# Constant matmuls ahead of TensorE's waits in a four-stage transformer kernel

### Which function is being tuned?

```python
x = x + tanh(g_xattn[0]) * L0_xattn(layernorm(x), ctx)   # stage one: local attention, layer norm, 1024-wide FFN
x = x + tanh(g_ffn[0])   * L0_ffn(layernorm(x))          # shared FFN (stage one), experts (stage two)
x = x + tanh(g_xattn[1]) * L1_xattn(layernorm(x), ctx)   # stage three: 3 iterations of slot attention:
#   sn = rmsnorm(slots); scores = (sn @ Wq.T) @ k_proj.T; attn = softmax over slots, then normalized
#   updates = attn @ v_proj; slots = gru_cell(updates, slots)
x = x + tanh(g_ffn[1])   * L1_ffn(layernorm(x))          # stage four: router (in stage three) and experts
```

### Which lines change?

A helper, `spin`, writes constant ones times constant ones (bf16, 128 by 128 weights and 512 columns) into a PSUM bank that is free at that point; nothing reads what it writes, and the next step that uses the bank starts it anew. Some 20 places call it with a fixed count ahead of a wait. At some of them TensorE first waits for an earlier event: that the bank is free, or that the wait to come is about to end.

```diff
--- before.py
+++ after.py
@@ -1425,6 +1425,12 @@
                         ins = pe.transpose(bank(h, k + c)[:, j * P:(j + 1) * P], src[:, j, c * P:(c + 1) * P], ident[:])
                 ins.then_inc(sem(name), 1)
 
+            def spin(free, n):
+
+                for _ in range(n):
+                    pe.matmul(free.rearrange("p (a b) -> p a b", b=P), ones_bf[:], ones_bf[:].unsqueeze(1).to_broadcast([P, TT, P]),
+                              start=True, stop=True)
+
             def parts(t, *at):
                 return tuple(t[(slice(None), i) + at] for i in two)
 
@@ -1452,15 +1458,25 @@
                 pe.matmul(bank(h, 1)[:, 0:TT * E], ones_bf[:], rbf[h][:, 1].rearrange("p j e -> p (j e)"), start=False, stop=True)\
                   .then_inc(sem("rank_ps"), 1)
 
+            def idle_bank(n, q):
+
+                pe.wait_ge(sem("slot_lo1"), split_count(n, 0))
+                if q:
+                    pe.wait_ge(sem("r_out"), C * q)
+                return bank(1, 2)
+
             pe.wait_ge(sem("pool_c"), 11)
             for stage, n, h in stages_a("pe"):
                 if stage == "turn":
+                    if n == 1:
+                        spin(bank(0, 3), 9)
                     pe.wait_ge(sem("emb"), n + 1)
                     if n >= 2:
                         pe.wait_ge(sem("dest"), n - 1)
                     turn(h, 0, EMB[h], "inT_ps")
                 elif stage == "qk":
                     if n == 0:
+                        spin(bank(0, 3), 10)
                         after(pe, "w3_split")
                     if n == 1:
                         after(pe, "ewT")
@@ -1504,6 +1520,9 @@
                             ins = pe.matmul(bank(h, b + c), w[:, j, c * P:(c + 1) * P], EWT[:, j], start=j == 0, stop=j == TT - 1)
                     ins.then_inc(sem(f"{stage}_ps"), 1)
                 elif stage == "attn":
+                    if h == 0:
+                        pe.wait_ge(sem("ekv"), n + 2)
+                        spin(bank(1, 0), 8)
                     pe.wait_ge(sem("yT"), n + 1)
                     if n == 0:
                         pe.wait_ge(sem("wplain_in"), 48)
@@ -1515,6 +1534,7 @@
                     pe.wait_ge(sem("r_norm"), n + 1)
                     turn(h, 2, S2[h], "aT_ps")
                 elif stage == "hid":
+                    spin(bank(h, 0), 10)
                     pe.wait_ge(sem("aT_lo"), C * (n + 1))
                     for m in range(HC):
                         if m >= 4:
@@ -1529,8 +1549,11 @@
                             ins = pe.matmul(token_banks(h, 0)[:, j], HB[h][:, m, j * P:(j + 1) * P], W2[:, m], start=m == 0, stop=m == HC - 1)
                     ins.then_inc(sem("ffn_ps"), 1)
                 elif stage == "xnT":
+                    if h == 1:
+                        spin(bank(h, 2), 10)
                     turn_xn(0, n, h, "xn")
                 elif stage == "logits":
+                    spin(bank(h, 0), (6, 4)[h])
                     logits(0, n, h)
                 elif stage == "lt":
                     logits_by_token(0, n, h)
@@ -1542,6 +1565,8 @@
                             ins = product(pe, bank(h, 2 + f % 2), parts(WS1, c, slice(f * P, (f + 1) * P)), parts(RT[h], c), c == 0, c == C - 1)
                         ins.then_inc(sem("sh_ps"), 1)
                 elif stage == "rank":
+                    if h == 0:
+                        spin(bank(1, 0), 10)
                     ranks(0, n, h)
                 elif stage == "table":
                     table_pe(pe, 0)
@@ -1572,6 +1597,12 @@
                         after(pe, "wih_lo")
                     else:
                         pe.wait_ge(sem("xnT_lo"), B + n - 1)
+                    if n == 0:
+                        spin(bank(0, 2), 16)
+                        pe.wait_ge(sem("rows0"), 16 * 2 * TT)
+                        spin(bank(0, 2), 8)
+                    elif n == 1:
+                        spin(bank(1, 2), 12)
                     pe.wait_ge(sem("slot0"), n + 1)
                     turn(h, 2, slots_in(n, h), "aT_ps")
                 elif stage == "ctxT":
@@ -1581,21 +1612,37 @@
                     turn(h, 0, context_in(n, h)[1], "inT_ps")
                 elif stage == "kk":
                     after(pe, "gt_lo")
+                    if n == 0:
+                        spin(bank(1, 3), 8)
+                    elif n == 2:
+                        spin(bank(1, 2), 11)
+                    elif n == 3:
+                        pe.wait_ge(sem("slot_lo0"), split_count(2, 0))
+                        spin(bank(0, 2), 11)
                     pe.wait_ge(sem("inT_lo"), B + n + 1)
                     for c in range(C):
                         for c2 in range(C):
                             ins = product(pe, bank(h, c), parts(GT, c2, slice(c * P, (c + 1) * P)), parts(RT[h], c2), c2 == 0, c2 == C - 1)
                     ins.then_inc(sem("kk_ps"), 1)
                 elif stage == "ss":
+                    if h == 1:
+                        spin(idle_bank(n, q - 1), 2)
                     pe.wait_ge(sem("slot_sq"), q + 1)
                     for j in range(TT):
                         for c in range(C):
                             ins = pe.matmul(bank(h, 0)[:, j:j + 1], S0[h][:, c, j * P:(j + 1) * P], ones[:, 0:1], start=c == 0, stop=c == C - 1)
                     ins.then_inc(sem("ss_ps"), 1)
                 elif stage == "rsb":
+                    if h == 1:
+                        spin(bank(1, 2), 2)
+                    elif it == 0:
+                        pe.wait_ge(sem("slot_lo0"), split_count(n, 0))
+                        spin(bank(0, 2), 6)
                     pe.wait_ge(sem("diag"), q + 1)
                     pe.matmul(bank(h, 1), ones[:], S1[h][:].rearrange("p j d -> p (j d)")[:, 0:T], start=True, stop=True).then_inc(sem("rsb_ps"), 1)
                 elif stage in ("scoreA", "scoreB"):
+                    if stage == "scoreA" and h == 0 and it == 0:
+                        spin(bank(0, 2), 10)
                     pe.wait_ge(sem("sn_lo"), q + 1)
                     if it == 0:
                         pe.wait_ge(sem("kk_lo"), n + 1)
@@ -1604,6 +1651,8 @@
                             ins = product(pe, bank(h, j), parts(KK[h], c, slice(j * P, (j + 1) * P)), parts(RT[h], c), c == 0, c == C - 1)
                         ins.then_inc(sem("score_ps"), 1)
                 elif stage == "upd":
+                    if h == 0:
+                        spin(bank(1, 2), 8)
                     pe.wait_ge(sem("vp"), q + 1)
                     for j in range(TT):
                         for m in range(TT):
@@ -1617,6 +1666,7 @@
                     d = "ab".index(stage[1])
                     if stage == "ha":
                         if q == 0:
+                            spin(bank(0, 3), 18)
                             pe.wait_ge(sem("cw_lo"), 1)
                             after(pe, "gbias")
                         pe.wait_ge(sem("uT_lo"), q + 1)
@@ -1633,21 +1683,29 @@
                         ins = product(pe, bank(h, b), parts(w, c, slice(o * P, (o + 1) * P)), parts(src, c), i == 0, i == len(factors) - 1)
                     ins.then_inc(sem("gru_ps"), 1)
                 elif stage == "final":
+                    if n == B - 1:
+                        spin(bank(0, 0), 9)
                     pe.wait_ge(sem(f"slot_new{h}"), slot_count(n, ITERS))
                     for j in range(TT):
                         for c in range(C):
                             ins = pe.transpose(token_banks(h, 0)[:, j, c * P:(c + 1) * P], HT[h][:, c, j * P:(j + 1) * P], ident[:])
                     ins.then_inc(sem("final_ps"), 1)
                 elif stage == "xnT":
+                    if h == 1:
+                        spin(bank(h, 2), 6)
                     turn_xn(1, n, h, "batch_c")
                 elif stage == "logits":
+                    spin(bank(h, 0), (10, 6, 4, 4)[n])
                     logits(1, n, h)
                 elif stage == "lt":
                     logits_by_token(1, n, h)
                 elif stage == "rank":
+                    spin(bank(h, 0), (10, 13, 10, 14)[n])
                     ranks(1, n, h)
             table_pe(pe, 1)
             pe.wait_ge(sem("m1_table"), 1)
+            pe.wait_ge(sem("scattered1"), 16 * 2 * TT * PAIRS * 2)
+            spin(bank(1, 0), 9)
             moe_pe(pe, 1)
```

### What does the profiler show before the change?

How to read it: one execution, slowest core, us unless ns; L and a number is a source line. 1 busy time by engine, 2 the same in 40 slices (tenths; PEclk the granted TensorE clock), 3 DMA queues, 4 the chain that set the end, 5 groups by cost and what they waited for, 6 DMA issues and landing times.

```text
span 1398.7 us, 16288 instructions
## 1 busy us (share of the span) xinstructions
PE 1077.2 (77%) x5482; PEld 880.9 (63%) x5482; DVE 744.4 (53%) x1778; ACT 385.2 (28%) x705; POOL 357.9 (26%) x290
## 2 busy tenths in 40 slices
PE   1988879887765764788998846999989259999940
PEld 1647766576565653566877734877867158999940
DVE  5466645656543535455555554354554746666643
ACT  1203122131232333124242223242432023333310
POOL 4304153141411233401010122010101533224235
PEclk9999989999778995799998966999989579999975
DMA  7700023000266560100000010000000664637435
GB/s 262 250 1 31 1 94 103 1 0 0 90 189 203 160 208 23 47 14 0 1 0 0 16 45 30 0 1 1 0 1 1 210 188 150 189 103 220 143 98 172
DMA packets 91886, 113.59 MB, mean 81 GB/s; under 512 B 6576, under 2 KB 77488, under 8 KB 91696
## 3 DMA queue, kind: packets, MB, share of 16 engines
q1 hardware_dynamic: 72480, 78.46, 17.2%
q0 software_dynamic: 19344, 34.35, 8.4%
HBM read 76.09 MB, written 36.70 MB: 81 GB/s over the span
## 4 chain that ended last, share of the span: by engine, by line
PE 50%; issue 17%; DVE 15%; ACT 5%; DMA 5%; POOL 5%; SPq 3%; DVEq 0%; POOLq 0%; another core or an unknown queue 0%; ACTq 0%
PE PS L198 12%; PE PS L200 11%; PE PS L199 11%; PE PS L1610 6%; DMA xg<-routed 3%; PE PS L1529 2%; PE PS L1504 2%; POOL routed L777 2%; POOL HB L837 2%; POOL rstd L770 1%; DVE SM L1343 1%; PE PS L1593 1%; PE PS L1425 1%; PE PS L1552 1%; ACT HB L1000 1%
## 5 line engine op out<-in xcount | busy, mean ns | idle before, releaser
L770 POOL TENSOR_TENSOR rstd<-ve,minus_half 128x4 f32<-128x4 f32 x40 | 40.6, 1015 | 416.0 <-DVE ve L1060 250.0
L198 PE MATMUL PS<-xt,split 128*128 128x256 f32 x412 | 121.3, 294 | 13.1 <-issue 10.0
L199 PE MATMUL PS<-xt,split 128*128 128x256 f32 x412 | 119.3, 290 | 0.0
L200 PE MATMUL PS<-xt,split 128*128 128x256 f32 x412 | 119.0, 289 | 0.0
L1610 PE MATMUL PS<-VP,HB 128*128 128x257 f32 x384 | 98.7, 422 | 15.7 <-DVE VP L1356 15.7
L1610 PEld LDWEIGHTS PS<-VP,HB 128*128 128x128 f32 x384 | 81.6, 214 | 34.6 <-DVE VP L1356 20.6
L456 POOL TENSOR_TENSOR split<-raw,split 128x1024 fp32r<-128x1024 f32 (+1 forms) x15 | 67.0, 4466 | 136.2 <-DMA raw<-down_w 82.2
L198 PEld LDWEIGHTS PS<-xt,split 128*128 128x128 f32 x412 | 82.2, 200 | 16.6 <-issue 12.9
L198 PE MATMUL PS<-split,hs 128*128 128x256 f32 x244 | 78.7, 322 | 11.5 <-DVE hs L516 9.9
L777 POOL DMA_INDIRECT routed<-S,dest x64 | 65.6, 1025 | 72.3 <-DVE dest L1139 54.7
L199 PEld LDWEIGHTS PS<-xt,split 128*128 128x128 f32 x412 | 82.1, 199 | 0.0
(11 more groups left out here) (299 smaller groups left out, 2746.4 us busy)
## 6 DMA issues: line engine op xcount, KB each, us to landing
xg<-routed SPq DMA_DIRECT2D x44, 256.0 KB, 2.7
outputs<-y SPq DMA_DIRECT2D x40, 256.0 KB, 3.2
outputs<-zeros SPq DMA_DIRECT2D x3, 2048.0 KB, 16.1
routed<-zeros SPq DMA_DIRECT2D x20, 256.0 KB, 4.7
raw<-m_w SPq DMA_DIRECT2D x16, 256.0 KB, 5.6
split<-m_w POOLq DMA_DIRECT2D x16, 256.0 KB, 3.8
x_base<-X SPq DMA_DIRECT2D x8, 512.0 KB
raw<-gate_w SPq DMA_DIRECT2D x8, 512.0 KB, 6.9
```

Source lines behind the costliest of these rows:

```text
L198: pe.matmul(out_, a[1], b[0], start=first, stop=False)
L199: pe.matmul(out_, a[0], b[1], start=False, stop=False)
L200: return pe.matmul(out_, a[0], b[0], start=False, stop=last)
L770: pool.tensor_tensor(rstd[h][:], ve[h][:], minus_half[:], ALU.pow).then_inc(sem("rstd_ready"), 1)
```

### What were the times without the change?

| | |
|---|---|
| time, median of 3 | 1393.45 us (1389.01 to 1393.64) |
| the profiled execution's own time | 1400.47 us |
| its span | 1398.7 us |
| mean granted TensorE clock | 0.881 |
| TensorE busy | 1077.2 us (77%) |
| VectorE busy | 744.4 us (53%) |
| ScalarE busy | 385.2 us (28%) |
| GpSimd busy | 357.9 us (26%) |

### What happened to the run time?

The edit saved 1.5% of the run time.

With the change the kernel takes 1370.63 us (median of 4 runs, 1365.54 to 1373.12), before 1393.37 us: ratio 0.9847, 95% interval 0.9823 to 0.9872, or 22.7 us less (18 to 25). The profiled execution took 1368.85 us, its span is 1367.1 us and its mean granted clock 0.936, up from 0.881. The profiled execution before took 1400.47 us, 7 us above its own median, so the two spans differ by 31.6 us, more than the medians do.

What follows compares the result with a forecast made beforehand. TensorE was taken to set the pace in stages one and three, slowed by clock lost in waits. Half of about 80 us regained, 40, less 8 for overlong filler, gives 32 us net: 1361 us, range 1335 to 1386.

Steps and rivals of the forecast that it cites:

- TensorE sets the pace: Stages one and three: TensorE busy for 27 to 34 of 35 us, the chain of waits mostly through it.
- five cold blocks: Blocks of 32 update matmuls, 9.94 us behind a wait, 6.93 us at full clock: 5 x 3 = 15 us held there.
- three in each pair: Update blocks of 32 matmuls: the slow time behind a wait, 9.94 us against 6.93, three times in each pair.
- The gross gain: Stages one and three and the second expert stage's start: low clock costs about 80 us, half regained, 40 us.
- Filler that outlasts its wait: Filler ahead of waits: 8 us lost where it outlasts them, mostly filler begun cold at 0.42 us a matmul.
- All of the filler: About 420 added matmuls of 512 columns, 208 ns each: some 88 us at full clock, 175 us at half clock.
- 32 net: Whole kernel: 40 us regained by the clock, less 8 us for filler that outlasts its wait.
- The ending on the other side: Filler fails to hold the clock, half outlasts its waits: about 1480 us; a third of that, 1423; slower given 0.06.

### Why was the prediction right, and what it mis-sized?

**The main cause.** The change is 22.7 us faster because the filler holds TensorE's granted clock at 2.4 GHz through its waits, so that the real matmuls behind them run at full speed. With the same 424 filler matmuls in the same places behind the same waits, but 8 columns wide instead of 512, the kernel took 1393.3 us against 1393.7 us before, with a mean clock of 0.884; with the full width it took 1370.6 us at 0.936. The Trainium skill, in "TensorE: Matmul & The Clock Gate", the section on the HAM clock gate, says that the slow clock is the default and that activity of the array lifts it, and names two levels, 1.2 and 2.4 GHz. The traces agree: their granted clock is 0.50 or 1.00 and nothing between, and in the kernel before the matmuls of a projection, 512 columns each, follow one another at 0.43 us behind an idle stretch and at 0.23 us later.

**The path.** It was forecast that TensorE sets the pace, busy for 27 to 34 of 35 us (at the change of pair it was 17), and that the gain shows there, in the update blocks above all: five cold blocks at 3 us each, 15 us in all. The blocks behind a wait did go from 8.9 to 10.1 us to 7.2 us, and each of them shortened the iteration by as much (75.0 to 72.2 us), with every other stretch of an iteration the same to 0.1 us. The term was a little too large. The profile before does have five cold blocks, and not three in each pair as was also said, since the first pair's first block took 7.20 us; they took 9.94, 10.01, 8.90, 10.07 and 10.12 us, and the change brought each to 7.21 and not to 6.93: 13.0 us in all. With filler inside the iterations alone the kernel was 9 us faster (5 to 13), and the traces show 10 us in stage three.

**The gross gain.** All low clock was priced at 80 us, (1 - clock) times busy time, and half of it taken as regained. By the same sum the changed kernel has 23 us left (27 with its first 70 us, for which the profile before shows a clock of 1.00 that its matmuls didn't have), so 53 to 57 us were regained in this measure, and the busy time of the real matmuls did fall by 50.6 us; the two profiled spans fell by only 31.6 us and the medians by 22.7. Half was thus the right order, and a guess that came out: the time that no real matmul covers, waits and filler, grew from 321.5 to 340.5 us. The first hidden-layer block shows how: it ends sooner, and the transpose behind it, which before followed without a wait, now stands 0.62 us until VectorE has written its input.

**Filler that outlasts its wait.** All of the filler was forecast to take 88 us at full clock and was busy for 111.5: the 208 ns of the forecast come from a count of matmuls that reach into a slice, while filler ran at 215 ns each, and some began cold. What outlasts its wait was set at 8 us, mostly for filler begun cold. The size was about right, the reason was not: the two costliest places ran their filler at full clock. The first is the attention's output product of the pair's first batch, where nothing was waited for: it starts 1.73 us later in each pair. The second is the first gate product, which 18 matmuls push back by 3.0 us (from the start of the first updates to it 17.2 us, without this filler 14.1); the next wait, for VectorE ahead of the second batch's updates, is shorter by 1.2 us for it. That is 6.5 us before what came back. The long wait that these 18 stand ahead of, 6.64 us, is in the profile before alone. The gate product there, with narrow filler, and in the changed kernel:

```profile
603.92 0.76 PE L198 MATMUL PS<-HTS,WHH 128*128 128x512 f32 x1 [6.64 <-DVE RT L1076]
```

```profile
596.08 0.47 PE L198 MATMUL PS<-HTS,WHH 128*128 128x512 f32 x1
```

```profile
585.87 4.06 PE L1431 MATMUL PS<-ones_bf 128*128 128x512 bf16 x18
589.57 0.58 PE L198 MATMUL PS<-HTS,WHH 128*128 128x512 f32 x1
```

The second batch's output product comes after 2.8 us of waiting and starts cold or not. With the change it became faster in the first pair (in two of three profiles with this filler) and slower in the second (in all three), 1.5 us each time. Before, both pairs, then with the change:

```profile
93.19 5.22 PE L1512 MATMUL PS<-WO,HB 128*128 128x256 f32 x16 [2.77 <-DVE HB L1223]
265.29 3.72 PE L1512 MATMUL PS<-WO,HB 128*128 128x256 f32 x16 [2.77 <-DVE HB L1223]
```

```profile
100.53 3.72 PE L1531 MATMUL PS<-WO,HB 128*128 128x256 f32 x16 [2.77 <-DVE HB L1223]
266.73 5.25 PE L1531 MATMUL PS<-WO,HB 128*128 128x256 f32 x16 [2.77 <-DVE HB L1223]
```

**What is missing.** In the stretches that repeat from trace to trace, stage one from its first projection to the first expert transpose takes 341.5 us with the change (341.5 to 343.7 in the three kernels with all or most of the filler there, 349 to 351 in the four without wide filler there). Stage three, from the 16th of its first 24 key-product matmuls to the first expert transpose of stage four, takes 570.5 us (588 to 592 in two kernels with narrow or no filler there; 601 in the profile of before, which lost 5 to 8 us ahead of that first gate product). That is 6 to 10 us and 17 to 22 us, together 23 to 32 us where 32 net were forecast. Run alone, the filler of stage one brought 10 us (5 to 12) and that of stage three 22 us (16 to 26). Together they brought 18 to 25 us. What lies outside these stretches wanders between single profiles by as much as is missing: the start 19.9 to 24.8 us, the first expert stage 143.9 to 146.4, the second 213.2 to 217.3. The late start of the changed kernel's profile isn't caused by the first two fillers: without them the time was 1368.6 us, and a kernel that has them started early. Whether the two gains truly overlap or the medians of a few runs hide some us stays open, and with it most of the 10 us between the 1361 us of the forecast and the 1370.6 measured.

**The ending on the other side.** The forecast named filler that neither holds the clock nor ends in time, at 1423 to 1480 us. Narrow filler is the first half of it: it doesn't hold the clock, and costs nothing. The second half didn't come: of the 56 groups of filler 34 ended 0.9 us or more before the next real matmul, and 12 ran into it without a gap.

### What carries over to other kernels?

Where TensorE sets the pace and waits for other engines again and again, compare the time of one block behind a wait with the same block in the middle of a busy stretch; the difference is what filler can win at most, here 1.7 to 2.9 us for a block of 32 matmuls. Fit the filler's length to the wait by the idle time left behind it, not to the clock: what outlasts the wait delays the path (3.0 us ahead of the first gate product, of which 1.2 came back). And take the wait from more than one profile: that one was 6.64 us long in the profile before and 0.5 us in two kernels with no filler at that place. A kernel with filler in the same places but a few columns wide is the control that shows whether it was the clock.

### What did the runs show of the hardware that was not expected?

- A busy TensorE can lose its clock. In the kernel before it was busy for 4.40 of the 5 us from 650 to 655 us, from 653.3 us on with the 16 matmuls of the sums of squares, which have one output column each, behind 0.6 us of waiting. The clock fell at 656 us, when score matmuls of 512 columns were running already:

```profile
650.00:652.50 2.50, 2.50 (x12) 1.00 0.00 0
652.50:655.00 2.50, 1.90 (x16) 1.00 0.00 0
655.00:657.50 2.50, 2.50 (x11) 0.71 0.00 0
657.50:660.00 2.50, 2.20 (x6) 0.61 0.00 0
```

  With 2 wide fillers ahead of the second batch's sums of squares, 2 ahead of its broadcast and 8 ahead of the updates, it stayed at 1.00 from these sums of squares through the updates in five of six iterations of the changed kernel; in the last it fell for 3.4 us and was back before the updates. Whether the short wait or the one-column matmuls made it fall was not tried.
- The clock that the page shows before TensorE's first long stretch can't be taken at its word: the kernel before has 1.00 there, but the trace's first record of the clock starts at 38.2 us, and the matmuls of its first projection follow one another at 0.43 us up to there and at 0.23 us from there on.
- Filler itself is cheap at full clock: 8 matmuls took 1.89 us and 10 took 2.32 us, 0.215 us for each more. The Trainium skill, in "TensorE: Matmul & The Clock Gate", the section on the HAM clock gate, gives 215.7 ns for this width at full clock. The trace agrees, with 215 to 216 ns from one start to the next. Begun cold, 10 took 3.2 to 3.7 us in the changed kernel.
